# Five of 112 edge groups get P from gathered rows of x instead of gathered rows of P

**Trace summary.** One profiled execution on the slowest core, in us unless ns is written; L12 is line 12 of the kernel. 1 busy time (PEld: TensorE's weight loads), 2 busy tenths in 40 slices (PEclk: granted clock), 3 DMA queues, 4 the chain that ended last, 5 costly groups with the idle time before them and its releaser, 6 DMA issues.

```text
span 2105.8 us, 58711 instructions
## 1 busy us (share of the span) xinstructions
PE 1892.4 (90%) x14932; PEld 1814.6 (86%) x14932; DVE 1760.3 (84%) x3874; ACT 1519.0 (72%) x3792; POOL 1521.3 (72%) x1608
## 2 busy tenths in 40 slices
PE   4769888899999999999999999999999999999997
PEld 3568888888999998999999899899998988998996
DVE  6968888888888888888888888888888888888885
ACT  4647666677777777777777777777777777777774
POOL 2467777777777777777777777777777777777773
PEclk9989999999999999999999999999999999999998
DMA  7777677777777777777777777777777777777773
GB/s 231 271 247 218 208 211 217 211 214 221 224 221 222 221 223 221 222 221 223 222 222 221 221 225 221 223 220 225 219 224 223 220 222 218 226 222 223 225 226 94
DMA packets 257544, 462.79 MB, mean 220 GB/s; under 512 B 72772, under 2 KB 172652, under 8 KB 257500
## 3 DMA queue, kind: packets, MB, share of 16 engines
q1 hardware_dynamic: 181804, 256.34, 39.1%
q0 software_dynamic: 75264, 205.62, 33.9%
q10 hardware_dynamic: 432, 0.33, 0.1%
HBM read 397.39 MB, written 50.83 MB: 213 GB/s over the span
## 4 chain that ended last, share of the span: by engine, by line
PE 26%; POOL 26%; DMA 20%; issue 13%; DVE 10%; SPq 2%; ACT 1%; POOLq 1%; DVEq 0%; ACTq 0%
POOL area L582 26%; DMA area<-P_dram,idx 18%; PE bank L1114 3%; PE bank L1118 3%; PE bank L1115 3%; PE bank L1117 3%; PE bank L1116 3%; DVE bank L908 3%; DVE hlo L935 2%; PE bank L1145 2%; PE bank L1146 2%; PE bank L1096 2%; DMA e_in<-in_edge_attr 2%; DVE elo L919 2%; DVE oh L927 1%
## 5 line engine op out<-in xcount | busy, mean ns | idle before, releaser
L582 POOL DMA_INDIRECT area<-P_dram,idx x1568 | 1482.8, 946 | 486.5 <-issue 431.4
L716 ACT ACTIVATE hhi<-bank 128x512 fp32r<-128x512 f32 x784 | 473.2, 604 | 428.7 <-DVE bank L908 320.9
L908 DVE TENSOR_TENSOR bank<-bank,area 128x512 f32<-128x512 f32 x784 | 544.2, 694 | 172.8 <-DMA area<-P_dram,idx 153.5
L935 DVE SCALAR_TENSOR_TENSOR hlo<-bank,hhi 128x512 fp32r<-128x512 f32 x784 | 538.0, 686 | 6.0 <-ACT hhi L716 0.3
L1114 PE MATMUL bank<-whi,ehi 128*128 128x256 f32 x1568 | 507.6, 324 | 31.6 <-DVE hlo L935 31.1
L1145 PE MATMUL bank<-hhi,oh 128*128 128x258 f32 x1568 | 475.6, 324 | 0.0
L1118 PE MATMUL bank<-Qlo,ohT 128*128 128x256 f32 x1568 | 444.6, 284 | 0.0
L1117 PE MATMUL bank<-Qhi,ohT 128*128 128x256 f32 x1568 | 444.6, 284 | 0.0
L1115 PE MATMUL bank<-wlo,ehi 128*128 128x256 f32 x1568 | 444.3, 283 | 0.0
L1116 PE MATMUL bank<-whi,elo 128*128 128x256 f32 x1568 | 443.6, 283 | 0.0
L919 DVE TENSOR_TENSOR elo<-bank,ehi 128x256 fp32r<-128x256 f32 x784 | 329.8, 421 | 105.1 <-ACT ehi L710 94.3
(11 more groups left out here) (74 smaller groups left out, 2267.7 us busy)
## 6 DMA issues: line engine op xcount, KB each, us to landing
e_in<-in_edge_attr SPq DMA_DIRECT2D x112, 896.0 KB
row<-local_row_dram SPq DMA_DIRECT2D x112, 448.0 KB, 5.2
area<-P_dram,idx POOLq DMA_INDIRECT x1568
sums_dram<-zeros SPq DMA_DIRECT2D x116, 129.0 KB
win<-sums_dram SPq DMA_DIRECT2D x112, 129.0 KB
sums_dram<-win_out SPq DMA_DIRECT2D x112, 129.0 KB
P_dram<-area SPq DMA_DIRECT2D x25, 512.0 KB, 3.4
S_in<-sums_dram SPq DMA_DIRECT2D x98, 129.0 KB
```

The costliest lines, as they stand in the source:

```text
L582: nc.gpsimd.indirect_dma_start(out=P_in[:, b, t, :], out_offset=None, in_=P_dram[:, :], in_offset=bass.IndirectOffsetOnAxis(ap=idx[:, g.k ...
L716: nc.scalar.activation(hhi[:, v.k % 2, :, 0:HID], pre[v.k % 2], ACT.Relu).then_inc(s.hi_ok, 1)
L908: nc.vector.tensor_tensor(pre[b], pre[b], P_in[:, g.k % 2, 2 * at:2 * at + 2, :], ALU.add).then_inc(s.pre_ok, 1)
L935: nc.vector.scalar_tensor_tensor(hlo[:, b, :, 0:HID], pre[b], 0.0, hhi[:, b, :, 0:HID].bitcast(f32), ALU.max, ALU.subtract).then_inc(s.lo_ ...
```

**Old kernel.**

| | before |
|---|---|
| time, median of 3 (lowest to highest) | 2113.25 us (2107.11 to 2113.73) |
| profiled execution: time, span | 2107.57 us, 2105.8 us |
| busy, TensorE matmul / VectorE / ScalarE / GpSimd | 1892.4 (90%) / 1760.3 (84%) / 1519.0 (72%) / 1521.3 (72%) us |
| granted clock of TensorE, mean | 0.98 |
| DMA | 462.79 MB, mean 220 GB/s |
| chain that ended last | PE 26%, POOL 26%, DMA 20%, issue 13%, DVE 10% |

**Reference program.**

```python
h = relu(layernorm(x))                                   # (x - mean) / sqrt(var + eps)
rel = concat([h[src], h[dst], edge_attr])                # E x 384
rel_effects = relu(rel @ re_w1 + re_b1) @ re_w2 + re_b2  # hidden 256, out 128
agg = segment_sum(rel_effects, dst, num_segments=N)
out = x + relu(concat([h, agg]) @ ea_w1 + ea_b1) @ ea_w2 + ea_b2
```

**Change tried.** For groups 0, 18, 42, 66 and 90, GpSimd gathers rows x[src] (512 bytes) into a tile of their own during the first stage; it skips these groups in the edge stage. There VectorE normalises the rows, TensorE transposes them, ScalarE applies ReLU and TensorE multiplies by w1a into the same PSUM sum. To make room, x goes through a ring of eight quads instead of staying in SBUF; the node update loads its tile of x again. The biases b1 and c2 are added by TensorE (a product of a one-row tile of ones with the bias) instead of on VectorE and GpSimd. In the first stage VectorE now normalises, ScalarE applies ReLU while it evicts h straight to its place and evicts P; the copies of h by DMA go away. The loops of the first stage are unrolled, and those of the edge stage become five, with the five groups outside of them.

```diff
-        GROUP_LOOPS = [rounded(4, LAG + 2, 4), rounded(LAG + 5, NG - 1, 4)]
+        GROUP_LOOPS = [(4, 16), (20, 40), (44, 64), (68, 88), (92, 108)]
+    X_GROUPS = (0, 18, 42, 66, 90)
...
+                def load_x(c):
+                    t0, t1 = 2 * c * QUAD, min(2 * (c + 1) * QUAD, FULL)
+                    at = t0 % (RING * QUAD)
+                    if c >= 4:
+                        sp.wait_ge(s.h_ok, 2 * (c - 3))
+                    sp.dma_start(x_ring[:, at:at + t1 - t0, :], x_rows[:, t0:t1, :]).then_inc(x_sem[c % 4], 16)
...
+                        sp.dma_start(x_in[:, t.k % 2, :], x[t.span(L), :]).then_inc(x_tile[t.k % 2], 16)
...
-                    nc.gpsimd.tensor_tensor(x_all[:, q.span(QUAD), :], x_all[:, q.span(QUAD), :],
-                                            c2_all[:, :].unsqueeze(1).to_broadcast([L, QUAD, D]), ALU.add).then_inc(s.x_biased, 1)
+                def gather_x(j):
+                    pool.wait_ge(x_idx_in[j], 16)
+                    for t in range(TG):
+                        nc.gpsimd.indirect_dma_start(
+                            out=x_src[:, j * TG + t, :], out_offset=None, in_=x[:, :],
+                            in_offset=bass.IndirectOffsetOnAxis(ap=x_idx[:, j, t:t + 1], axis=0)).then_inc(x_gathered[j], 16)
+
+                for j in range(NX):
+                    gather_x(j)
...
+                        if from_x(g):
+                            return
...
+                def keep_hT(q):
+                    act.wait_ge(s.hT_ps, q + 1)
+                    nc.scalar.activation(hT_all[:, q * QUAD * L:(q + 1) * QUAD * L], hT_bank[q % 2][:, :], ACT.Relu).then_inc(s.hT_ok, 1)
...
+                        if from_x(u.group(PAIRS)):
+                            nc.scalar.activation(hsT[:, u.k % 2, :], eT_bank[u.k % 2][:, 2 * L:4 * L], ACT.Relu).then_inc(s.hsT_ok, 1)
...
+                        if from_x(g):
+                            dve.sem_inc(s.pre_ok, 1)
+                        else:
+                            dve.wait_ge(gathered[g.k % 2][at], 32 * (g.uses(2) - x_before(g)))
+                            nc.vector.tensor_tensor(pre[b], pre[b], P_in[:, g.k % 2, 2 * at:2 * at + 2, :], ALU.add).then_inc(s.pre_ok, 1)
...
+                    if u.turn is None:
+                        for j, x in enumerate(X_GROUPS):
+                            i = u.k - (x * PAIRS - 10)
+                            if x and 0 <= i < PAIRS:
+                                take_x_stats(j, (2 * i, 2 * i + 1))
+                            if x and i == 8:
+                                invert_x_std(j)
+                            if 0 <= u.k + 2 - x * PAIRS < PAIRS:
+                                normalise_x(j, u.k + 2 - x * PAIRS)
...
-                    nc.tensor.matmul(node_bank[1][:, 0:HID], hTw[:, g.k % 2, :], w1b[:, :], start=True, stop=True).then_inc(s.Qw_ps, 1)
+                    nc.tensor.matmul(node_bank[1][:, 0:HID], hTw[:, g.k % 2, :], w1b[:, :], start=True, stop=False)
+                    nc.tensor.matmul(node_bank[1][:, 0:HID], ones[0:1, :], b1_row[:, :], start=False, stop=True).then_inc(s.Qw_ps, 1)
...
+                        nc.tensor.matmul(node_bank[0][:, 0:D], ones[0:1, :], c2_row[:, :], start=False, stop=True).then_inc(s.o_ps, 1)
...
+                    if from_x(g):
+                        j = X_GROUPS.index(g.k)
+                        pe.wait_ge(s.xn_ok, j * PAIRS + at + 1)
+                        for t in range(2):
+                            mm = nc.tensor.transpose(eT_bank[u.k % 2][:, (2 + t) * L:(3 + t) * L], x_src[:, j * TG + 2 * at + t, :], ident[:, :])
...
+                            if from_x(g):
+                                mm = nc.tensor.matmul(o, hsT[:, b, of_tile], w1a[:, :], start=False, stop=True)
```

More of the change, by code:

```diff
@@ L44, in bass_gnn_preln_layer_kernel @@
     NTR = -(-N // L)
-    XQ = [0, 2, 5, *range(10, NQ, 5), NQ]
-    NXC = len(XQ) - 1
+    RING = 8
+    NXC = -(-NQ // 2)
     TG = 14
@@ L104, in bass_gnn_preln_layer_kernel @@
         one_col = sb("one_col", [L, 1])
+        middle = sb("middle", [L, 1])
+        keep_col = sb("keep_col", [L, 1])
+        fill_col = sb("fill_col", [L, 1])
         ones = sb("ones", [L, L])
@@ L108, in bass_gnn_preln_layer_kernel @@
         begins = sb("begins", [1, NG], i32)
-        x_all = sb("x_all", [L, NT, D])
+        x_ring = sb("x_ring", [L, RING * QUAD, D])
+        x_src = sb("x_src", [L, NX * TG, D])
+        x_idx = sb("x_idx", [L, NX, TG], i32)
+        x_stats = sb("x_stats", [L, TG, 6])
+        x_mv = sb("x_mv", [L, TG, 2])
+        x_std = sb("x_std", [L, TG])
+        x_rstd = sb("x_rstd", [L, TG])
+        hsT = sb("hsT", [L, 2, 2 * L])
+        x_in = sb("x_in", [L, 2, D])
         hT_all = sb("hT_all", [L, NPAD])
-        AREA = 36 * 1024
+        AREA = 29 * 1024
         area = sb("area", [L, AREA // 4])
@@ L148, in bass_gnn_preln_layer_kernel @@
         stats = early(2, QUAD * 6)
[L149 to L152, removed]
+        mv = early(NT, 2)
+        std = early(NT)
+        rstd = early(NT)
         P_out = early(4, QUAD, HID)
@@ L224, in bass_gnn_preln_layer_kernel @@
         gathered = [[sem(f"gathered{b}_{u}") for u in range(PAIRS)] for b in range(2)]
-        x_in = [sem(f"x_in{c}") for c in range(NXC)]
-        hT_kept = [s.hT_kept0, s.hT_kept1, s.hT_kept2, s.hT_kept3]
+        x_sem, x_tile = [s.x_in0, s.x_in1, s.x_in2, s.x_in3], [s.x_tile0, s.x_tile1]
+        x_idx_in = [sem(f"x_idx_in{j}") for j in range(NX)]
+        x_gathered = [sem(f"x_gathered{j}") for j in range(NX)]
         P_st = [s.P_st0, s.P_st1, s.P_st2, s.P_st3]
@@ L294, in rounded, with from_x, x_before @@
             return (a, a + max(0, b - a) // unroll * unroll)
-        GROUP_LOOPS = [rounded(4, LAG + 2, 4), rounded(LAG + 5, NG - 1, 4)]
-        EDGE_LOOPS = [rounded(4 * PAIRS, (LAG + 2) * PAIRS, UNROLL), rounded((LAG + 5) * PAIRS, (NG - 1) * PAIRS, UNROLL)]
+        GROUP_LOOPS = [(4, 16), (20, 40), (44, 64), (68, 88), (92, 108)]
+        EDGE_LOOPS = [(a * PAIRS, b * PAIRS) for a, b in GROUP_LOOPS]
+        def from_x(g):
+            if g.turn is None:
+                return g.k in X_GROUPS
+            assert not any(g.k <= x <= g.last for x in X_GROUPS)
+            return False
+        def x_before(g):
+            assert g.turn is None or not any(g.k <= x <= g.last for x in X_GROUPS)
+            return sum(x <= g.k and x % 2 == g.k % 2 for x in X_GROUPS)
         def apart(eng):
@@ L318, in load_x @@
                 def load_x(c):
[L319 to L323, removed]
+                    t0, t1 = 2 * c * QUAD, min(2 * (c + 1) * QUAD, FULL)
[3 more added lines that the diff above has]
+                    sp.dma_start(x_ring[:, at:at + t1 - t0, :], x_rows[:, t0:t1, :]).then_inc(x_sem[c % 4], 16)
+                for c in range(2):
+                    load_x(c)
+                sp.dma_start(recv[0:96, :], dst[0:96 * GE].rearrange("(g e) -> g e", e=GE)).then_inc(s.dst_in, 16)
+                sp.dma_start(recv[96:NG - 1, :], dst[96 * GE:(NG - 1) * GE].rearrange("(g e) -> g e", e=GE)).then_inc(s.dst_in, 16)
                 sp.dma_start(recv[NG - 1:NG, :], dst[TAIL0:E].rearrange("(g e) -> g e", e=GE)).then_inc(s.dst_in, 16)
-                for c in range(1, NXC):
+                for c in range(2, 4):
                     load_x(c)
@@ L341, in _, with store_locals @@
                     sp.dma_start(c1[:, :], ea_b1.rearrange("(k p) -> p k", p=L)).then_inc(s.weights_in, 16)
[L344 to L348, removed]
                 def store_P(q):
                     sp.wait_ge(s.P_ok, 2 * (q.i + 1))
-                    if q.turn is not None:
-                        apart(sp)
                     sp.dma_start(P_rows[bass.ds(q.i, 1)].rearrange("o p t c -> (o p) t c"),
                                  P_out[:, q.k % 4, :, :]).then_inc(P_st[q.k % 4], 16)
[L357 to L367, removed]
+                def store_locals():
+                    sp.wait_ge(s.tail_masked, 1)
+                    sp.dma_start(local_dram, local[0:NG, :]).then_inc(s.local_st, 16)
+                    sp.wait_ge(s.row_ok, 2)
+                    sp.dma_start(local_row_dram, local_row[0:NG, :]).then_inc(s.local_st, 16)
                 def edge_slice(g, size):
@@ L384, in _ @@
                 load_idx(Step(1))
-                run(sp, NQ + 1, node_step, 4, [rounded(2, 10, 4), rounded(11, NQ, 4)])
+                for q in range(NQ):
+                    if q % 2 == 0 and 4 + q // 2 < NXC:
+                        load_x(4 + q // 2)
+                    if q == 2 * (NXC - 4):
+                        load_x_rest()
+                    if q == 11:
+                        store_locals()
+                    store_P(Step(q))
                 windows = {}
@@ L436, in load_sums @@
                     sp.dma_start(S_in[:, t.k % 2, :], sums_dram[t.span(L), :]).then_inc(S_sem[t.k % 2], 16)
+                    if t.least(2):
+                        sp.wait_ge(s.o_ok, t.i - 1)
+                        apart(sp)
```

(219 more changed lines are left out.)

142 lines of the change are left out of this document (50 added, 92 removed).

**Forecast.** The prediction took GpSimd's issue of gathers to bound the edge stage. From 2113 us it took 87 for gathers and 10 for the first stage and added 6 for stalls: 2022 us, range 1998 to 2065.

**Outcome.** The kernel now needs 1.3% less time.

| | before | after |
|---|---|---|
| time, median (lowest to highest) | 2111.66 us (2107.11 to 2113.73), 4 runs | 2084.49 us (2082.80 to 2085.74), 4 runs |
| ratio to before, 95% interval | | 0.9874 (0.9855 to 0.9893) |
| span of the profiled execution | 2105.8 us | 2081.0 us |

What follows compares the result with a forecast made beforehand.

Steps and rivals of the forecast that it cites:

- What bounds the kernel before: Edge stage: GpSimd's issue of gathers sets the pace, one every 1.25 us, fourteen making 17.5 us a group.
- 87 us off GpSimd's path: Edge stage: 70 of 1568 gathers leave GpSimd's path, 70 x 1.25 = 87 us saved.
- The first stage ends 10 us earlier: First stage: VectorE loses P eviction (33.8 us) and shift (15.1 us), gains normalising; ends some 10 us earlier.
- The engines would need 16.1 us a group without their waits for gathers: Edge stage: without VectorE's waits for gathered rows, the engines other than GpSimd need about 16.1 us a group.
- The step that failed: TensorE, edge stage: one-row bias product at most 0.6 us a group, node tile's shorter; engines at 16.6 to 16.9 us.
- 24 groups regain the skipped one: Edge stage: GpSimd runs a group ahead at each skip; 24 groups regain 24 x 0.7 = 17 us.
- some 8 us of TensorE work for a special group: Edge stage: TensorE gets some 8 us of added work in each of the five groups.
- The 6 us that its sum allows for stalls: Whole kernel: nearly all of the gain is kept, with some stalls, entered as + 6 us.
- The rival: Edge stage: engines can't go below 17.5 us, GpSimd stalls later, added TensorE work gives about 2140 us; slower 0.06.

**Why the prediction was wrong.**

The main cause: the change adds two bias products of one row to each group of edges, and these cost TensorE 1.43 us a group, measured from start to start. They lift TensorE to 17.2 us a group, almost the 17.5 us that GpSimd needs to issue a group's gathers. The five special groups (those that get P from gathered rows of x) need 9.7 us more each, so that 24 groups with one of them take 17.6 us a group on average. TensorE became the limit, and gathers taken off GpSimd no longer shortened the kernel. With the same products over 128 rows instead of one, and nothing else changed, the kernel took 2033.1 us instead of 2084.5: 51 of the 62 us between forecast and measurement.

- **What bounds the kernel before**: right. GpSimd issues a gather every 1.25 us, 17.5 us a group. Adding the one-row products to that kernel alone cost 5 us, with TensorE 99% busy instead of 93% and the groups 17.51 us apart as before: there was room on TensorE, and none on GpSimd.
- **87 us off GpSimd's path**: they came off GpSimd, which then waited for free buffers instead (95.2 us from 200 to 2000 us and up to 12.7 at a stretch; before 42.7 us and never over 0.3). With the five groups left out and the rest of the change kept, the kernel took 2084.0 us, so on balance the measured gain holds nothing of the 87 us.
- **The first stage ends 10 us earlier**: the direction was right, the size too small. The first gather of P starts 20 us earlier, and 26 without the five groups, whose gathers of x hold GpSimd until 95 us. The new first stage gives the measured gain: 27 us with the five groups, 25 with them left out, each against the kernel before in the same measurement. Which of the edits to that stage gave it stays open.
- **The engines would need 16.1 us a group without their waits for gathers**: borne out, in part by luck. With the bias products over 128 rows, which cost 0.65 us, a group took 16.6 us, which leaves 16.0. But the 16.1 was worked out from the waits of VectorE, and the engine that needs this time is TensorE: at 17.2 us a group it was 100% busy and VectorE 88%.
- **The step that failed: the one-row products "at most the 0.6 us that the Q product shows", and less for the node tile**, which gave 16.6 to 16.9 us a group. They measured 0.83 and 0.60 us, 1.43 together. The 0.6 us was the busy time of a product of 128 rows divided by a count; it says nothing of a product with another height. The same two products over 128 rows cost 0.43 and 0.22 us. With the one-row products in, TensorE alone needs 17.2 us.
- **24 groups regain the skipped one**: this hung on the same number, and on a second omission. When GpSimd skips a group it runs 17.5 us ahead, and the other engines have to make this up before the next skip. At 17.2 us a group they regain 24 x (17.5 - 17.2) = 7 us, not 17. And a special group is not free for them: the groups around one took 9.7 us more than plain ones, so the lag to make up is 17.5 + 9.7 = 27 us. Even with the cheaper products 24 x (17.5 - 16.6) = 22 us fall short of it, and TensorE still has 78% of the chain there. The prediction named some 8 us of TensorE work for a special group, and the trace shows about that much, but the lag was set at "just the group that was skipped". The 6 us that its sum allows for stalls came from no row.
- **The rival** (the engines can't go below 17.5 us, GpSimd merely stalls later, and the kernel gets slower): plain groups do go below, by 0.3 us, but with the special groups counted in the average is 17.6. So its picture of GpSimd stalling later is what the trace shows. The slower kernel did not come: from the first gather of P to the end the change takes 1986 us where the kernel before takes 1990, and the first stage got shorter.

**What to carry to other kernels.**

Before work is taken off the engine that sets the pace, price what is put on the next one in line: TensorE's other work took 15.8 us of a group of 17.5, and the one-row products filled 1.43 of the 1.7 us left. They cost the kernel before 5 us, and hold the new one 51 us above what it does with products of 128 rows. Price a product by the starts around one of the same shape, not by a busy time per count from another shape, and add the dearer groups to the average. And where a change consists of two parts, run each alone: here the gathers of x brought nothing until the bias products, a side effect, were made cheaper.

**What the runs showed of the hardware that was not expected.**

- Here a one-row product between 128-row products cost more than one of full height. With 256 columns it added 0.83 us against 0.43 over 128 rows, with 128 columns 0.60 against 0.22: about 0.4 us more at both widths. The delay lies on both sides: from the Q product's start to the one-row product's start there are 0.53 us (0.43 over 128 rows), and from there to the second summing product 0.85 (0.55). The Trainium skill, page "TensorEngine Tiling (Array Packing)", section "Key Properties", says that changing the tiling mode drains TensorE. A delay of the same size at both widths agrees with that; the runs changed only the height, and show neither the drain itself nor that a one-row product runs in another tiling mode.
- The Trainium skill, page "TensorE: Matmul & The Clock Gate", section "Why this matters for your kernels", says in its row on small-K matmuls that a single matmul of 32 rows takes the same time as one of 128. No run here has a product of 32 rows; one row in a stream of 128-row products cost 0.4 us more.
- GpSimd issued gathers of 512-byte rows at the pace of those of 1 KB rows: mostly one every 1.25 us, 70 in the 91 us from 3.84 to 95.20.
